# Mixture's router logits ahead of its first block, its routing in four parts, and the value bias weighed on GpSimd

### What is the reference?

```python
x = x + tanh(g_xattn[0]) * xattn0(ctx, layernorm(x), ...)      # stage 1, the resampler
x = x + tanh(g_ffn[0])   * ffn0(layernorm(x), ...)              # stage 2, the mixture
x = x + tanh(g_xattn[1]) * xattn1(layernorm(x), ctx, ...)       # stage 3
x = x + tanh(g_ffn[1])   * ffn1(layernorm(x), ...)              # stage 4

def xattn0(x, latents, ...):            # 8 heads of 128
    xn = layernorm(x) * gamma_media + beta_media;  ln = layernorm(latents) * gamma_lat + beta_lat
    q = ln @ Wq + bq
    k, v = split(concatenate([xn, ln], axis=1) @ Wkv + bkv)
    attn = softmax(q @ k.T * 128 ** -0.5)                       # per head
    return (attn @ v) @ Wo + bo         # the bias of v reaches the output as bv @ Wo

def ffn0(x, ...):                       # 64 experts of 64, top 8, and 2 shared ones of 512
    probs = softmax(x @ router_w + router_b)
    tw, ti = top_k(probs, 8);  tw = tw / sum(tw)
    routed = sum over e of  cw[:, e] * (silu(x @ w1[e] + b1[e]) @ w2[e] + b2[e])   # cw: tw where ti == e, else 0
    shared = sum over s of  silu(x @ sw1[s] + sb1[s]) @ sw2[s] + sb2[s]
    return routed + shared
```

### What was edited?

- The product of the value bias with the output weights leaves TensorE. GpSimd multiplies the eight blocks of weights by the bias and adds them up, in steps 6 to 9 of the first stage, and TensorE sums over the partitions with one matmul by ones in step 11 instead of eight products in step 5. VectorE's additions to the residual move to step 11, and the load of the mixture's first weights behind them.
- The mixture makes its router logits ahead of block 0's hidden columns. ScalarE loads the table of Silu and rounds the weights of blocks 1 and 2 before it rounds the tokens, and keeps the logits before block 0's activation. GpSimd starts on the low parts of the weights only when the normalised tokens are made.
- The routing on VectorE goes in four parts instead of three, behind blocks 0 to 3, and with fewer operations: the weights of the top 8 are summed from the top 8 themselves, and one fused operation replaces the comparison and the product. The gate weights are turned ahead of the projection in block 5, not behind it. They are kept by ScalarE before block 5's high part, and the halo's go to DRAM straight from VectorE's tile.

```diff
@@ -186,7 +186,7 @@
         hmx, hsum, yh = sb("hmx", [R_HEADS, 1]), sb("hsum", [R_HEADS, 1]), sb("yh", [P, KT])
         tbo = sb("tbo", [P, DIM])
         tg = S.tg[:, 0:1]
-        one = sb("one", [P, 1])
+        one, unit = sb("one", [P, 1]), sb("unit", [P, 1])
         NST = 2 * TILES + 3
         MEDIA = 2 * TILES + 1
         zh = sb("zh", [1, DIM])
@@ -196,6 +196,7 @@
         ps = ctx.enter_context(nc.psum_tensor("x0_ps", [P, 8, CH], F32))
         scores = ps[:, 0:3, 0:SN]
         TURN, PV, JOB, YB = 3, 5, 6, 7
+        BO_W = 11
         SPIN0, SPIN1 = 55, 8
         HS = 3
         h_scores = ps[0:R_HEADS, HS:HS + 3, 0:SN]
@@ -222,6 +223,7 @@
             sem(n) for n in ("xq_made", "hq_done", "hq_made", "ha_done", "ha_hi", "ha_made", "hs_done", "hs_read", "h_exp", "h_normed",
                              "h_tail", "h_turned", "h_hi", "h_lo", "h_spread"))
         row_kept, row_turned = sem("row_kept"), sem("row_turned")
+        bv_wo, unit_set = sem("bv_wo"), sem("unit_set")
         bo_done, tbo_made, yh_added, yh_turned = (sem(n) for n in ("bo_done", "tbo_made", "yh_added", "yh_turned"))
         block = ctx.enter_context(nc.Block())
 
@@ -351,17 +353,18 @@
                 if n % 2 == 1 and 3 <= n and n // 2 + 1 < R_PAIRS:
                     sp.wait_ge(v_split, n // 2 + 1)
                     sp.dma_start(raw_v[:, :], A["wv"][n // 2 + 1]).then_inc(d_v, 16)
-                if n == 3:
-                    sp.wait_ge(bo_done, 1)
-                    sp.dma_start(S.wraw[:, :], A["wmoe"][0]).then_inc(S.moe_w, 16)
                 if n >= 2 and n - 1 < R_HEADS:
                     sp.wait_ge(wo_split, n - 1)
                     sp.dma_start(raw_o[:, :], A["wo"][n - 1]).then_inc(d_o, 16)
+                if n == 4:
+                    sp.wait_ge(bo_done, 1)
+                    sp.dma_start(S.wraw[:, :], A["wmoe"][0]).then_inc(S.moe_w, 16)
 
         @block.gpsimd
         def _(pool):
             own = Chain(pool, pool_own)
             pool.memset(one[:, :], 1.0).then_inc(one_set, 1)
+            own.step(pool.memset(unit[:, :], 1.0))
             for t in (kvh, kvl):
                 own.step(pool.memset(t[:, :, DUP + R_KV:KVW].bitcast(F32), 0.0))
             own.step(pool.memset(pth[1][:, :, PAIR:PAIR + 2].bitcast(F32), 0.0))
@@ -427,6 +430,21 @@
             pool.wait_ge(ha_done, 1)
             pool.wait_ge(x_turned, len(XJ))
             pool.memset(p[:, :, DUP + R_KV:PW], 0.0).then_inc(pads_set, 1)
+            def weigh_wo(i):
+
+                own.wait()
+                if i == 0:
+                    pool.wait_ge(d_wo, 16)
+                    pool.wait_ge(d_cols, 16)
+                if i < 4:
+                    two = wo_all[:, 2 * i:2 * i + 2, :]
+                    own.step(pool.tensor_tensor(two, two, S.col("bv")[:, 2 * i:2 * i + 2].unsqueeze(2).broadcast_to([P, 2, DIM]), ALU.mult))
+                elif i < 7:
+                    a, b = ((0, 2), (4, 6), (0, 4))[i - 4]
+                    own.step(pool.tensor_tensor(wo_all[:, a:a + 2, :], wo_all[:, a:a + 2, :], wo_all[:, b:b + 2, :], ALU.add))
+                else:
+                    pool.tensor_tensor(wo_all[:, 0, :], wo_all[:, 0, :], wo_all[:, 1, :], ALU.add).then_inc(bv_wo, 1)
+
             for w in range(END):
                 n, s = w // TILES, w % TILES
                 if w == 3:
@@ -450,6 +468,9 @@
                     split_kq(n + 2)
                 if s == 2 and n < R_HEADS:
                     split_o(n)
+                if 6 <= w < 10:
+                    weigh_wo(2 * w - 12)
+                    weigh_wo(2 * w - 11)
             spread(R_HEADS - 1)
 
         @block.scalar
@@ -740,9 +761,10 @@
                                       ALU.subtract)
                     r = slice(R_SET, 2 * R_SET)
                     dve.tensor_tensor(hph[r, R_FULL, :], ps[r, PV, n:n + R_HEADS], hph[r, R_FULL, :].bitcast(F32), ALU.subtract).then_inc(h_lo, 1)
-                if w == 5:
+                if w == BO_W:
                     dve.wait_ge(bo_done, 1)
                     dve.wait_ge(d_rows, 16)
+                    dve.wait_ge(y_added, 3)
                     own.link(dve.tensor_tensor(tbo[:, :], ps[:, YB, 0:DIM], S.rows[:, ROW_BO0:ROW_BO0 + DIM], ALU.add))
                     dve.wait_ge(tanhed, 1)
                     dve.tensor_scalar(tbo[:, :], tbo[:, :], tg, None, ALU.mult).then_inc(tbo_made, 1)
@@ -914,6 +936,8 @@
                 elif u >= 1:
                     pe.wait_ge(y_added, u)
                 else:
+                    pe.wait_ge(job_lo, EARLY)
+                if u == 3:
                     pe.wait_ge(tbo_made, 1)
                 for m, k in THIRD.items():
                     if u == UPH * k - 2:
@@ -992,14 +1016,10 @@
                         last = pe.transpose(ps[:, PV, c * R_HEADS:(c + 1) * R_HEADS], ph[:, DUP + c * P:DUP + (c + 1) * P],
                                             ident[0:R_HEADS, 0:R_HEADS])
                     last.then_inc(h_turned, 1)
-                if w == 5:
-                    pe.wait_ge(job_lo, EARLY)
-
-                    pe.wait_ge(d_wo, 16)
-                    for n in range(R_HEADS):
-                        last = pe.matmul(ps[:, YB, 0:DIM], S.col("bv")[:, n:n + 1].broadcast_to([P, P]), wo_all[:, n, :],
-                                         start=(n == 0), stop=(n == R_HEADS - 1))
-                    last.then_inc(bo_done, 1)
+                if w == BO_W:
+                    pe.wait_ge(y_added, 3)
+                    pe.wait_ge(bv_wo, 1)
+                    pe.matmul(ps[:, YB, 0:DIM], unit[:, :].broadcast_to([P, P]), wo_all[:, 0, :], start=True, stop=True).then_inc(bo_done, 1)
                 for part in range(2):
                     u = behind(w, PV_LAG + part, 2)
                     if u is not None:
@@ -1104,6 +1124,7 @@
         lgT = sb("lgT", [EXPERTS, ALL * P])
         lg, pr, rep = (sb(n, [P, ALL, EXPERTS]) for n in ("lg", "pr", "rep"))
         s5, top = sb("s5", [P, ALL]), sb("top", [P, ALL, TOPK])
+        warm = sb("warm", [P, 1])
         cwf = sb("cwf", [EXPERTS, NT])
         cw_rows = nc.dram_tensor("moe_cw_rows", (EXPERTS, NT), F32, kind="Internal").ap()
         tg = S.tg[:, 2:3]
@@ -1165,7 +1186,7 @@
 
                 q, s = u - R, (u - R) % NG
                 if q == 0:
-                    sp.wait_ge(cw_stored, 16)
+                    sp.wait_ge(cw_stored, 32)
                 if q >= NG:
                     sp.wait_ge(gate_done, q - NG + 1)
                 for i in range(2):
@@ -1173,14 +1194,16 @@
 
             for u in range(BLOCKS):
 
+                if u == R - 3:
+                    sp.wait_ge(cw_ready, 1)
+                    sp.dma_start(cw_rows[:, OWN:NT].rearrange("e t -> t e"), rep[0:2, TILES, :], allow_slow_non_contiguous=True).then_inc(cw_stored, 16)
+                    sp.wait_ge(cwf_kept, 1)
+                    sp.dma_start(cw_rows[:, 0:OWN], cwf[:, 0:OWN]).then_inc(cw_stored, 16)
                 v = u + AHEAD
                 g = v // WGRP + NRAW - 1
                 if v % WGRP == 0 and g < BLOCKS // WGRP:
                     sp.wait_ge(w_split, v)
                     load_moe_weights(sp, A, raws[g % NRAW][:, :], g, raw_in[g % NRAW])
-                if u == R - 3:
-                    sp.wait_ge(cwf_kept, 2)
-                    sp.dma_start(cw_rows, cwf[:, :]).then_inc(cw_stored, 16)
                 if u == XJOB0:
                     sp.wait_ge(X.split, XPARTS)
                     F.load(sp, A)
@@ -1195,6 +1218,7 @@
             pool.tensor_copy(rwh[:, :, :], rw).then_inc(rw_high, 1)
             pool.wait_ge(rw_high, 1)
             pool.tensor_tensor(rwl[:, :, :], rw, rwh[:, :, :].bitcast(F32), ALU.subtract).then_inc(rw_split, 1)
+            pool.wait_ge(z_ready, ALL)
             for u in range(BLOCKS):
                 if u == AHEAD + 2 + XPARTS:
                     X.pool_clear(pool, ident)
@@ -1224,17 +1248,27 @@
             act.wait_ge(stats, 1)
             act.activation(S.root[:, :], S.var[:, :], ACT.Sqrt).then_inc(rooted, 1)
             high(0)
+            act.activation(warm[:, :], tg, ACT.Silu)
+            for u in range(1, AHEAD):
+                high(u)
             for i in range(3):
                 act.wait_ge(x_turned, i + 1)
                 act.activation(xh[:, :, token_part(i)], turned_part(ps, i), ACT.Copy).then_inc(x_hi, 1)
-            for u in range(1, AHEAD):
-                high(u)
+            high(AHEAD)
+            act.wait_ge(routed, 1)
+            act.wait_ge(zeroed, 2)
+            act.activation(lgT[:, 0:OWN], ps[0:EXPERTS, ROUTE, :], ACT.Copy).then_inc(lg_kept, 1)
+            act.activation(lgT[:, OWN:NT], ps[0:EXPERTS, HALO_LG, 0:2], ACT.Copy).then_inc(lg_kept, 1)
+            high(AHEAD + 1)
             for u in range(BLOCKS):
                 act.wait_ge(hid_done, u + 1)
                 bias = S.col("sb1")[:, u:u + 1] if u < R else S.col("b1")[:, u - R:u - R + 1]
```

(35 more changed lines are left out.)

### What did one profiled run look like?

How to read it: one execution, slowest core, us unless ns; L and a number is a source line. 1 busy time by engine, 2 the same in 40 slices (tenths; PEclk the granted TensorE clock), 3 DMA queues, 4 the chain that set the end, 5 groups by cost and what they waited for, 6 DMA issues and landing times. The chain is left out here.

```text
span 504.6 us, 9318 instructions; the slowest of 8 cores (499.8 to 504.6 us)
## 1 busy us (share of the span) xinstructions
PE 468.4 (93%) x3524; PEld 435.9 (86%) x3524; DVE 336.7 (67%) x746; ACT 287.4 (57%) x574; POOL 132.1 (26%) x235
## 2 busy tenths in 40 slices
PE   6998899999999999999996989999999988898775
PEld 6596898999999999999995879999999977676663
DVE  2844777777677767778867642443765568768796
ACT  2642663555554555555533855754667847775583
POOL 0513102031111202001102464943894302000010
PEclk9799999999999999999997989999999999999999
DMA  6610042101000100000004523589565100000001
GB/s 184 196 42 2 1 136 84 31 2 53 1 31 2 32 2 1 10 1 12 3 0 122 220 84 95 168 262 244 164 174 184 64 0 2 2 1 1 1 2 42
DMA packets 13411, 33.54 MB, mean 66 GB/s; under 512 B 1821, under 2 KB 5367, under 8 KB 11703
## 3 DMA queue, kind: packets, MB, share of 16 engines
q1 hardware_dynamic: 12951, 32.56, 20.9%
q10 hardware_dynamic: 416, 0.39, 0.3%
HBM read 32.28 MB, written 0.66 MB: 65 GB/s over the span
## 5 line engine op out<-in xcount | busy, mean ns | idle before, releaser
L441 POOL COPY x_p<-x_p 128x26 f32<-128x26 f32 x64 | 11.1, 205 | 178.1 <-ACT x_p L534 178.1
L506 ACT ACTIVATE x_pth<-x_ps 128x512 fp32r<-128x512 f32 (+1 forms) x96 | 46.9, 527 | 17.6 <-PE x_ps L860 17.1
L659 DVE TENSOR_TENSOR x_ptl<-x_ps,x_pth 128x512 fp32r<-128x512 f32 (+1 forms) x96 | 50.2, 551 | 9.3 <-ACT x_pth L506 8.8
L1324 DVE TENSOR_TENSOR moe_gl<-moe_ps,moe_gh 128x514 fp32r<-128x514 f32 x40 | 27.6, 693 | 34.9 <-ACT moe_gh L1244 34.9
L1373 PE MATMUL moe_ps<-moe_xh,moe_wh 128*128 128x258 f32 x160 | 46.7, 292 | 4.4 <-DVE moe_gl L1324 2.8
L860 PE MATMUL x_ps<-all_ident,x_p 128*128 128x128 f32 x320 | 45.8, 274 | 1.4 <-DVE all_wraw L730 1.1
L715 DVE TENSOR_SCALAR_CACHE_REDUCE x_p<-x_ps 128x1182 f32<-128x1182 f32 x32 | 44.4, 1386 | 3.8 <-PE x_ps L872 2.3
L1373 PE MATMUL moe_ps<-moe_xl,moe_wh 128*128 128x258 f32 x160 | 45.7, 286 | 0.0
L1373 PE MATMUL moe_ps<-moe_xh,moe_wl 128*128 128x258 f32 x160 | 45.6, 285 | 0.0
L1389 PE MATMUL moe_ps<-moe_gl,moe_wh 128*128 128x256 f32 (+1 forms) x160 | 45.5, 284 | 0.0
L1389 PE MATMUL moe_ps<-moe_gh,moe_wh 128*128 128x256 f32 (+1 forms) x160 | 45.4, 284 | 0.1
(11 more groups left out here) (413 smaller groups left out, 1445.9 us busy)
## 6 DMA issues: line engine op xcount, KB each, us to landing
moe_gate<-moe_cw_rows SPq DMA_DIRECT2D x64, 128.5 KB, 5.3
all_wraw<-in_wmoe SPq DMA_DIRECT2D x5, 1024.0 KB, 6.5
moe_raw<-in_wmoe SPq DMA_DIRECT2D x5, 1024.0 KB, 6.1
x_early<-in_wf SPq DMA_DIRECT2D x1, 2048.0 KB, 14.7
x_raw_kq<-in_wkq SPq DMA_DIRECT2D x7, 256.0 KB, 2.9
x_early<-in_xc SPq DMA_DIRECT2D x1, 1562.0 KB, 11.1
all_wraw<-in_wq SPq DMA_DIRECT2D x1, 1024.0 KB, 11.6
x_raw_v<-in_wv SPq DMA_DIRECT2D x4, 256.0 KB, 4.7
```

Source lines behind the costliest of these rows:

```text
L506: act.activation(turn_dst(pth, x, lo, hi), turn_src(x, g), ACT.Copy).then_inc(hi_done, 1)
L659: last = dve.tensor_tensor(turn_dst(ptl, x, lo, mid), turn_src(x, g)[:, 0:mid - lo, :], turn_dst(pth, x, lo, mid).bitcast(F32), ALU.subtract)
L1324: dve.tensor_tensor(halves(gl[:, u % 2, :]), hid(u), halves(gh[:, u % 2, :]).bitcast(F32), ALU.subtract).then_inc(g_split, 1)
```

### What were the times without the change?

| | |
|---|---|
| time, median of 3 | 506.36 us (505.58 to 508.72) |
| profiled execution | 506.37 us; span 504.6 us on the slowest core (499.8 to 504.6) |
| mean granted clock of TensorE, by core | 0.982 to 0.992 |
| busy share | PE 93%, PEld 86%, DVE 67%, ACT 57%, POOL 26% |
| granted clock, slices 22 to 24 of 40 (265 to 303 us) | 0.7, 0.9, 0.8 |
| granted clock, 290 to 294, 294 to 298, 298 to 302 us | 1.00, 0.63, 0.95 |
| PE waiting for DVE moe_gl | 2.8 us in 2 waits, longest 2.2 us |
| the step of the value bias | about 66 to 85 us |
| the mixture's entry | its first logits or hidden matmul at 277.5 us |

### What was expected?

The prediction took TensorE, 93% busy, to bound the kernel in both places; 2.9 + 0.6 + 3.7 - 0.5 = 6.7 us saved led to 499.7 us. It predicted 499.9 us, between 497.3 and 503.8 us.

### Faster or slower?

Faster: a run takes 1.5% less time than it did.

The changed kernel takes 0.9848 of the time before (95% interval 0.9806 to 0.9890): from 506.36 us to about 498.7 us.

A forecast was written before the change was run, and what follows sets the result against it.

The forecast's parts named there:

- The bias product: Step 5 of the first stage: 16 matmuls of 3.3 us issue become two of about 0.4 us, 2.9 us saved.
- The wait for block 3's low part and the slow restart: Mixture's routing: in four parts, TensorE's 2.20 us wait and the half clock behind it go, some 3.7 us saved.
- The entry: Mixture's entry: GpSimd held back, about 1 us less ahead of the tokens, ScalarE's rounding takes back some 0.4: 0.6 us saved.
- The gate weights' early turning: Block 5, ahead of the projection: TensorE waits up to 1.3 us if VectorE's last operations are stretched; counted 0.5 us against.
- The logits ahead: Mixture's entry: logits ahead of block 0 only swap places on TensorE; no gain or cost counted.
- The way to the other side: Block 5's gate-weight wait past 2 us with half clock, plus VectorE stretched in steps 6 to 9: ends at 507.5 us.

### Why was the prediction right, and where some of its steps were not?

The main cause of the outcome: two independent pieces of time on TensorE, which bounds the kernel in both places, went away. With the bias product alone moved to GpSimd the kernel took 2.7 us less (ratio 0.9947, interval 0.9926 to 0.9967); with the mixture's part alone 3.6 us less (0.9929, 0.9897 to 0.9962). Together the ratio was 0.9848 (0.9806 to 0.9890), about 498.7 us. The forecast was 499.9 us between 497.3 and 503.8 us; its sum of 2.9 + 0.6 + 3.7 - 0.5 = 6.7 us leads to 499.7 us. That the sum came so near to the 6.8 us by which the mean span fell is in part luck: 0.5 us was counted for a cost that did not come, and a cost of 0.6 us was counted at nothing.

**The bias product, forecast at 2.9 us.** Right in size and cause. Sixteen matmuls became two of 0.38 us, and the time to the mixture's start fell by 3.0 us in the mean over the cores, 2.65 us with that part alone. GpSimd's eight operations take some 9 us, but lie in its pauses, and TensorE's waits for VectorE in those steps stayed at 0.9 to 1.0 us in all.

**The wait for block 3's low part and the slow restart, forecast at 3.7 us.** The wait was rightly found: 2.20 us before, none after. From the first logits or hidden matmul to block 6 the cores needed 3.5 us less, 20.34 instead of 23.87 us. With three parts and the old operations put back into the changed kernel, 2.8 us of that came back, and a wait of 2.19 us on every core. But two things in the step were off. First, its cause. The routing's last part stood ahead of block 3's low part on VectorE, and the step put the gain down to dividing the routing in four: "in four parts no part is longer than about 2 us". Either half of the remedy is enough: with four parts and the old operations the stretch took 20.87 us, with three parts and the new ones 20.50 us. What matters is that VectorE's work between the low parts of blocks 2 and 3 falls from 4.7 us to at most 2.5 us in either. Second, the slow restart is not the wait's fixed price. In one and the same execution of the kernel with three parts and the old operations, one core had a granted clock of 1.00 over the 4 us around its restart and another 0.57, both after 2.19 us of wait; the stretch took 22.8 or 24.2 us. Before, seven cores of eight had the longer one (24.0 to 24.1 us against 22.5 us), with the value bias alone moved only three of eight. So 2.2 to 2.4 us of the term are sure and 1.5 us hang on the moment. Nor is it pure chance: in the three kernels profiled with this wait (the one before, the one with the value bias alone moved, and the one with three parts and the old operations), all 11 cores whose clock had come back late at the mixture's entry fell to the lower clock at the restart or soon behind it, and 1 of the 13 others. The Trainium skill, TensorE: Matmul & The Clock Gate, Part 1 (The HAM clock gate), says that how many matmuls run slow after a kernel's start differs from run to run, with the phase of the clock gate at that moment. The two cores above differ in the same way, here behind a wait inside the kernel.

**The low part was late because VectorE was held up, not only loaded.** Of the 4.7 us, about 2.5 us are the excess of three products of 128x320 that took 0.99, 1.46 and 1.52 us, where such a product takes 0.49 us with GpSimd idle. GpSimd ran its own two-input products then. VectorE and GpSimd in the kernel before, on its slowest core:

```profile
289.61 0.99 DVE L1311 TENSOR_TENSOR moe_rep<-moe_rep,moe_pr 128x320 f32<-128x320 f32 x1
290.63 1.46 DVE L1312 TENSOR_TENSOR moe_pr<-moe_pr,moe_rep 128x320 f32<-128x320 f32 x1
...
289.39 0.86 POOL L1548 TENSOR_TENSOR x_wl<-x_early,x_wh 128x312 fp32r<-128x312 f32 x1 [4.34 <-ACT x_wh L1543]
...
290.42 1.32 POOL L1210 TENSOR_TENSOR moe_wl<-moe_raw,moe_wh 128x512 fp32r<-128x512 f32 x1
...
292.79 1.26 POOL L1210 TENSOR_TENSOR moe_wl<-moe_raw,moe_wh 128x512 fp32r<-128x512 f32 x1
```

The ends tell how it comes about. The three products end at 290.60, 292.09 and 294.40 us, each 0.35 us after the GpSimd operation that was under way when it began (290.25, 291.74 and 294.05 us). The same holds for all 128 such products on the eight cores of this kernel and of five others: each ended 0.34 to 0.41 us after that operation. The small operation of 128x5 that took 1.25 us at the mixture's entry also ended with GpSimd's, 0.02 us after it. So a product is not slowed by a factor; it lasts until GpSimd's operation is over, and a third of a microsecond more. One that began just before that end took only 0.48 us, and then GpSimd's next 128x512 operation took 1.59 instead of some 1.3 us. A sum over the same 320 elements, which reads one tensor, stayed at 0.49 us beside GpSimd, and so did the low parts, which read one operand from PSUM, at 0.69 us. The Trainium skill, VectorE: DVE Perf Modes, section "Two Vector instructions with no wait between them", states that the second of two SBUF inputs comes through a read interface shared with GpSimd; the rows agree. That is why fewer operations help more than their count: the products over tensors of 320 fell from three to two, and each one can cost a whole operation of GpSimd.

**The entry, forecast at 0.6 us: the mechanism missed.** The step held that the mixture's first matmul would follow the normalised tokens, which VectorE was to make sooner with GpSimd held back. VectorE's small operation did fall from 1.25 to 0.17 us, and the tokens came about 1.1 us sooner after the mixture's start. But TensorE makes 24 idle transposes first to win back its clock, and turned the tokens only behind them: on the slowest core of the changed kernel,

```profile
265.79 5.35 PE L60 MATMUL moe_ps<-all_ident 128*128 128x128 f32 x24 [1.74 <-PEq L139]
270.93 1.57 PE L1092 MATMUL moe_ps<-all_ident,moe_gate 128*128 128x128 f32 x10
```

while VectorE had begun on the tokens at 268.52 us and made them in 1.70 us. The turning begins 4.1 to 4.3 us after the mixture's start where the clock comes back early, and 5.0 to 5.15 us where it comes late, before as after. With the late clock the first matmul by tokens follows at 7.7 to 8.3 us before and at 8.0 to 8.2 us after: nothing is gained. With the early clock it follows at 7.3 us in the kernel before and with the value bias alone, and at 7.0 to 7.1 us in every kernel with the mixture's part, some 0.2 us less. There the last tokens had come during the turning, which took 1.59 us on core 2 of the kernel before and takes 1.25 us on core 0 of the changed one. The mean gained 0.4 us mostly because five cores instead of two had the early clock in these executions, which cannot be put down to the change: with the value bias alone, whose entry is that of before, five of eight had it too. The step ought to have asked what TensorE was doing when the tokens came.

**The gate weights' early turning, counted at 0.5 us against the change.** It cost nothing: the weights were ready at 289.84 us and the turning began at 290.94 us, right behind the hidden columns of block 5.

**The logits ahead, held to be worth nothing, as a mere exchange of places on TensorE.** The time of the slowest core shows no difference: with them put back behind block 0 the ratio was 0.9851, against 0.9848. The traces do: the stretch from the first matmul by tokens to block 6 took 19.7 to 19.8 us with them put back and 20.3 to 20.4 us with them ahead, on every core. So this part of the change cost 0.6 us, and the rest of the mixture's part gained 4.1 us in this stretch, of which 3.5 us are left.

**The way to the other side** (a new wait for the gate weights, and VectorE's small operations stretched by GpSimd in steps 6 to 9 until TensorE waits) did not come. One small operation of VectorE takes 0.70 instead of 0.23 us beside GpSimd there, but it took 0.66 us in the kernel before too, beside a weight operation that the change did not add.

### What carries over to other kernels?

Find the engine that bounds, and count only what leaves its queue or its waits: matmuls taken out of a full queue came off the end almost whole, and a faster start of the tokens behind a fixed row of idle transposes gave at most 0.2 us. Where a side task on VectorE lies between the evictions, what counts is the longest piece between two of them, with each of its operations on two SBUF inputs priced to end only behind the GpSimd operation under way; cutting the operations and dividing the task are two remedies for the same wait, and their gains do not add. Price a wait of TensorE as the wait, with the slow restart as a chance on top of it.

### What did the runs show of the hardware?

- After waits of the same 2.19 us in one execution the granted clock stayed at 1.00 on one core and was 0.57 on another in a window of 4 us around the restart. Matmuls then started 0.12 us apart (the level of 2.4 GHz) or 0.21 us apart (1.2 GHz). In the three kernels with such a wait 12 of 24 cores fell to the lower level at the restart or soon behind it.
- A product of 128x320 on VectorE with both inputs in SBUF took 0.49 us with GpSimd idle. Beside GpSimd's two-input products it took 0.48 to 1.52 us, and ended 0.34 to 0.41 us after the GpSimd operation under way in all 128 cases; a reduction of 128x320 took 0.49 us either way.
- The slowest core carries more than the change. From block 6's turning to the mixture's end single cores took between 107.3 and 112.7 us in these kernels, and one part of it is the first gate's way through DRAM. On core 1 of the changed kernel, VectorE and TensorE:

```profile
303.42 0.70 DVE L1348 TENSOR_TENSOR moe_ps<-moe_ps,moe_gate 128x514 f32<-128x514 f32 x1 [5.96 <-DMA moe_gate<-moe_cw_rows]
...
305.62 0.36 PE L1397 MATMUL moe_ps<-moe_xh,moe_wh 128*128 128x258 f32 x1 [1.73 <-DVE moe_gl L1350]
```

  On core 2 the same gate kept VectorE for 2.50 us and TensorE not at all. Why it comes late on some cores was not tried. Means over all cores told the experiments apart where the times of the slowest core left them unclear.
